# Row maxima over three quarters of the scores, one shift-row matmul a group, and weight maxima by a broadcast matmul

**Profiler page.** How to read it: one execution, slowest core, us unless ns; L and a number is a source line. 1 busy time by engine, 2 the same in 40 slices (tenths; PEclk the granted TensorE clock), 3 DMA queues, 4 the chain that set the end, 5 groups by cost and what they waited for, 6 DMA issues and landing times.

```text
span 908.3 us, 21377 instructions; the slowest of 8 cores (892.2 to 908.3 us)
## 1 busy us (share of the span) xinstructions
PE 752.6 (83%) x8332; PEld 484.9 (53%) x8332; DVE 572.9 (63%) x1343; ACT 461.5 (51%) x940; POOL 372.7 (41%) x374
## 2 busy tenths in 40 slices
PE   0359487889889887798998999899978898999992
PEld 0134254445455444464554555456545557999991
DVE  2668675884788387567867785866735533534446
ACT  2334263665366464566665865676746653323223
POOL 2525442673376263546644773754323430000002
PEclk9979698999899999699999999999989999999997
DMA  8335236466365545365656647544654720300002
GB/s 262 104 102 142 81 91 177 157 184 180 87 186 148 164 120 165 98 181 155 177 161 201 186 122 206 144 143 112 193 179 115 244 74 13 118 1 3 2 2 93
DMA packets 74659, 119.72 MB, mean 132 GB/s; under 512 B 26176, under 2 KB 37440, under 8 KB 72512
## 3 DMA queue, kind: packets, MB, share of 16 engines
q1 hardware_dynamic: 74560, 118.37, 44.2%
HBM read 75.28 MB, written 14.74 MB: 99 GB/s over the span
## 4 chain that ended last, share of the span: by engine, by line
PE 54%; DVE 15%; issue 10%; DMA 7%; SPq 6%; POOL 5%; ACT 3%; DVEq 0%; POOLq 0%; ACTq 0%
PE ps L747 41%; SPq L623 5%; PE ps L824 4%; PE ps L873 4%; PE ps L855 2%; POOL pt L1236 2%; DMA piece<-in_w_ff 2%; DVE m L1416 2%; DVE unmaxed L1409 1%; DMA moments<-moments_dram 1%; POOL xn L1229 1%; DVE mxall L1415 1%; DMA xs<-in_x_nat 1%; DVE stats L1288 1%; PE ps L836 1%
## 5 line engine op out<-in xcount | busy, mean ns | idle before, releaser
L1236 POOL TENSOR_TENSOR pt<-p,pt 128x512 f16<-128x512 f32 (+7 forms) x256 | 198.2, 781 | 289.0 <-ACT p L1051 280.8
L747 PE MATMUL ps<-xn,w_in 128*128 128x512 f16 (+1 forms) x1152 | 222.7, 341 | 12.7 <-issue 9.5
L1409 DVE CUSTOM_DVE_ANT_0 unmaxed<-ps,mask_q 128x512 bf16<-128x512 f32 x256 | 170.6, 687 | 96.1 <-PE ps L824 95.8
L747 PE MATMUL ps<-w_in,xn 128*128 128x512 f16 x768 | 191.0, 387 | 0.2 <-DVE kstage L1391 0.2
L1048 ACT ACTIVATE pt<-ps,exp_scale 128x512 f16<-128x512 f32 (+7 forms) x256 | 129.1, 504 | 119.6 <-PE ps L857 119.6
L747 PEld LDWEIGHTS ps<-xn,w_in 128*128 128x128 f16 x1152 | 94.4, 102 | 89.3 <-issue 22.5
L1051 ACT ACTIVATE p<-ps,exp_scale 128x512 f32<-128x512 f32 (+7 forms) x256 | 129.4, 506 | 20.4 <-POOL pt L1236 20.4
L873 PEld LDWEIGHTS ps<-v,pt 128*128 128x128 f16 x2048 | 95.4, 98 | 60.0 <-POOL pt L1236 10.6
L824 PE MATMUL ps<-ks,qs 96*128 96x512 f16 x256 | 98.8, 391 | 26.6 <-DVE mx L1409 20.9
L747 PEld LDWEIGHTS ps<-w_in,xn 128*128 128x128 f16 x768 | 74.0, 99 | 78.6 <-issue 6.7
L873 PE MATMUL ps<-v,pt 128*128 128x65 f16 x2048 | 105.7, 194 | 11.5 <-POOL pt L1236 10.0
(11 more groups left out here) (126 smaller groups left out, 926.0 us busy)
## 6 DMA issues: line engine op xcount, KB each, us to landing
ks<-kstage SPq DMA_DIRECT2D x384, 64.0 KB, 2.0
piece<-in_w_ff SPq DMA_DIRECT2D x64, 256.0 KB, 3.9
xt<-in_x_t SPq DMA_DIRECT2D x26, 512.0 KB, 4.1
xs<-in_x_nat SPq DMA_DIRECT2D x24, 512.0 KB, 5.7
ff_dram<-piece_parts SPq DMA_DIRECT2D x32, 256.0 KB, 3.4
moments<-moments_dram SPq DMA_DIRECT2D x7, 1024.0 KB, 7.2
pt<-in_x_nat SPq DMA_DIRECT2D x8, 512.0 KB, 7.7
xn<-ff_dram SPq DMA_DIRECT2D x4, 1024.0 KB, 10.1
```

The lines of the kernel that those rows point to most:

```text
L747: last = nc.tensor.matmul(out, lhs(x, e), rhs(y, e), start=start and e == 0 and k == 0, stop=stop and e == EC - 1 and k == len(PASSES) - 1 ...
L1236: nc.gpsimd.tensor_tensor(pt_v[:, u, 1, :, u * OWN:NQ], p32[:, count % 2, :, 0:NQ - u * OWN], pt_v[:, u, 0, :, u * OWN:NQ], ALU.subtract). ...
L1409: nc.vector.tensor_tensor_reduce(unmaxed[:, count % 2], ps[:, MAXB + count % 2, :], mask_q[:, half * HALF:(half + 1) * HALF], 1.0, MASKED, ...
```

**Old kernel.**

| | before |
|---|---|
| median of the runs | 909.11 us |
| the profiled execution: span of its slowest core | 908.3 us (the other cores 892.2 to 905.8 us) |
| TensorE busy, whole span | 752.6 us (83%) |
| VectorE / ScalarE / GpSimd busy | 572.9 / 461.5 / 372.7 us |
| 0 to 110 us: TensorE / VectorE / GpSimd busy | 48.6 / 67.4 / 44.0 us |
| 160 to 740 us, 29 groups: TensorE / VectorE / ScalarE / GpSimd busy | 514.9 / 400.1 / 350.5 / 298.7 us |
| 740 to 908 us: TensorE busy | 148.4 of 168 us |
| VectorE's mask and maximum of a 128x512 chunk | 687 ns, x256 |

**Computes.**

```python
# B, T, E, H, D = 8, 1024, 512, 16, 32
def attention(query, key, value, w_in, w_out):          # causal self attention of layernorm(x)
    q, k, v = split heads of einsum('bte,fe->btf', query, w_in)
    scores = einsum('bhqd,bhkd->bhqk', q / sqrt(D), k)
    scores = where(causal, scores, -inf)
    attn = softmax(scores)
    return einsum('btf,ef->bte', einsum('bhqk,bhkd->bhqd', attn, v), w_out)

def ffn(x, ...):                                        # recurrence over the 8 batches as time steps
    ft = sigmoid(xt @ wf.T + c @ uf.T + bf); it = sigmoid(...); gt = tanh(...)
    c = ft * c + it * gt
    return tanh(x @ wo.T + c_final @ uo.T + bo)

x = x + attention(layernorm(x), ...)
x = x + ffn(layernorm(x), ...)
```

**Modification.** The chunks of a group go from 8 to 6. Query rows 64 to 127 alone can see the keys 512 to 1023, so the late halves of two heads are computed as two 64-row matmuls into the two halves of one bank, read by one VectorE instruction, and moved (two copies of 64x2) into the start values of the four early chunks. `max_parts` goes from four to two instructions. The two parts of each of four heads' maxima are held in 8 of 32 rows, so that one matmul writes them; it writes them into the scores' bank instead of a work bank, and ScalarE copies them to all four heads. The constant rows of the keys then select the two rows of their head, so they are filled by a GpSimd copy instead of a memset. The maximum of each weight over the partitions goes through a matmul with the identity and a VectorE maximum instead of GpSimd's `partition_all_reduce`, and a `pow` is put among the constants.

```diff
+LATE = NQ // 2
+CHUNKS = HG // 2 + HG
...
-MADE_FIRST, MADE_SHIFTS, MADE_ONES, MADE_ZEROS, MADE_ALL = 7, (8, 10, 11), 9, 12, 13
+MADE_SELECT, MADE_FIRST, MADE_SHIFTS, MADE_ONES, MADE_ZEROS, MADE_ALL = 11, 12, (13, 15, 16), 14, 17, 18
+
+MAX_AT = {1: (0,), 2: (1, 2), 3: (3,), 4: (4,), 5: (5,)}
+FIRST_MAX_AT = {2: (0, 1), 3: (2, 3), 4: (4, 5)}
...
         add("weight_tops", r)
+        add("weight_turn", r)
         add("weight_split", r)
...
-            maxima = [("max_chunk", n + 1, 2 * (u - 2) + k) for k in range(2)] if n + 1 < GROUPS and 2 <= u <= 5 else []
+            maxima = [("max_chunk", n + 1, k) for k in MAX_AT.get(u, ())] if n + 1 < GROUPS else []
...
+            elif not tops and unit_index(n, u) == scale_at - SCALE_LATER + 1:
+                add("piece_turn")
...
-        if stage in ("first_turn", "queries", "max_rows", "heads_turn", "project_out", "ln2_turn", "output_x", "output_c") or \
+        if stage in ("weight_turn", "first_turn", "queries", "heads_turn", "project_out", "ln2_turn", "piece_turn", "output_x",
+                     "output_c") or \
                 stage in ("keys", "values_in") and at[-1] == 1:
...
-        mx = sb("mx", [P, 2, HG], F32)
+        mx_late = sb("mx_late", [P, HG // 2], F32)
+        mx_from = sb("mx_from", [P, HG], F32)
         mxall = sb("mxall", [P, HG], F32)
-        m32 = sb("m32", [P, HG], F32)
-        mparts = sb("mparts", [P, HG, D], F16)
+        mparts = sb("mparts", [P, D], F16)
+        row_select = sb("row_select", [P, HG], F32)
...
+
+        def rows_bank(n):
+
+            return ps[3 * D:P, SCB + unit_index(n, 0) % 2, 0:NQ]
+
+        def spread(column):
+
+            return column.bitcast(BF16)[:, 1:2].broadcast_to([P, P])
 
...
+            def weight_turn(r):
+
+                use = USE["weight_turn", r]
+                first, last = ROUNDS[r]
+                take(use)
+                pe.wait_ge(made, MADE_FIRST)
+                pe.wait_ge(w_top, last)
+                for i in range(first, last):
+                    at = (i - first) * P
+                    turned_top = nc.tensor.matmul(work(use)[:, at:at + P], spread(top[:, i:i + 1]), identb[:, :],
+                                                  start=i == first, stop=i == last - 1, skip_group_check=True)
+                turned_top.then_inc(work_ready, 1)
+
+            def piece_turn():
+
+                use = USE["piece_turn",]
+                take(use)
+                pe.wait_ge(ff_topped, 1)
+                nc.tensor.matmul(work(use)[:, 0:P], spread(ff_top[:, :]), identb[:, :], start=True, stop=True
+                                 ).then_inc(work_ready, 1)
+
             def max_chunk(n, k):
 
                 b, g = divmod(n, NG)
-                h, half = divmod(k, 2)
-                count = n * 2 * HG + k
+                count = n * CHUNKS + k
                 if k == 0:
                     pe.wait_ge(k_stacked, 16 * STACK_DMAS * (n + 1))
                     pe.wait_ge(q_stacked, 16 * STACK_DMAS * (b + 1))
                 if count >= 2:
                     pe.wait_ge(max_read, count - 1)
-                nc.tensor.matmul(ps[:, MAXB + count % 2, :], qs[0:3 * D, b % 2, g, h, :],
-                                 ks_v[0:3 * D, n % K_SLOTS, h, half * HALF:(half + 1) * HALF],
-                                 start=True, stop=True).then_inc(max_ready, 1)
+                if k < HG // 2:
+
+                    for half in (1, 0):
+                        h = 2 * k + 1 - half
+                        late = nc.tensor.matmul(ps[half * LATE:(half + 1) * LATE, MAXB + count % 2, :],
+                                                qs[0:3 * D, b % 2, g, h, LATE:NQ], ks_v[0:3 * D, n % K_SLOTS, h, HALF:T],
+                                                start=True, stop=True, tile_position=(0, half * LATE), skip_group_check=True)
+                    late.then_inc(max_ready, 1)
+                else:
+                    h = k - HG // 2
+                    nc.tensor.matmul(ps[:, MAXB + count % 2, :], qs[0:3 * D, b % 2, g, h, :],
+                                     ks_v[0:3 * D, n % K_SLOTS, h, 0:HALF], start=True, stop=True).then_inc(max_ready, 1)
 
             def max_rows(n):
 
-                use = USE["max_rows", n]
-                take(use)
                 if n == 0:
                     pe.wait_ge(made, MADE_FIRST)
+                else:
+                    pe.wait_ge(exp_done, unit_index(n, 0) - 1)
                 pe.wait_ge(max_split, n + 1)
-                for h in range(HG):
-                    last = nc.tensor.matmul(work(use)[3 * D:P, h * NQ:(h + 1) * NQ], mparts[:, h, :], ident16[:, :],
-                                            start=h == 0, stop=h == HG - 1, tile_position=(0, 3 * D),
-                                            skip_group_check=True)
-                last.then_inc(work_ready, 1)
+                nc.tensor.matmul(rows_bank(n), mparts[:, :], ident16[:, :], start=True, stop=True,
+                                 tile_position=(0, 3 * D), skip_group_check=True).then_inc(rows_ready, 1)
...
 
             def max_rows(n):
                 b, g = divmod(n, NG)
-                use = USE["max_rows", n]
-                filled(use)
-                nc.scalar.activation(qs[3 * D:P, b % 2, g], work(use)[3 * D:P, :].rearrange("p (h q) -> p h q", h=HG),
+                act.wait_ge(rows_ready, n + 1)
+                nc.scalar.activation(qs[3 * D:P, b % 2, g], rows_bank(n).unsqueeze(1).broadcast_to([D, HG, NQ]),
                                      ACT.Copy).then_inc(max_in, 1)
 
...
-                nc.gpsimd.memset(mparts[:, :, :], 0.0).then_inc(made, 1)
-                pool.wait_ge(made, 5)
-                for tile in (ident16, identb):
-                    nc.gpsimd.affine_select(out=tile[:, :], in_=tile[:, :], compare_op=ALU.not_equal, fill=1.0, base=0,
-                                            pattern=[[-1, P]], channel_multiplier=1).then_inc(made, 1)
+                nc.gpsimd.memset(mparts[:, :], 0.0).then_inc(made, 1)
+                nc.gpsimd.memset(mx_from[:, :], MASKED).then_inc(made, 1)
+                nc.gpsimd.memset(row_select[:, :], 0.0).then_inc(made, 1)
+                pool.wait_ge(made, 7)
+                nc.gpsimd.tensor_tensor(var_eps[:, :], eps[:, :], power[:, :], ALU.pow).then_inc(made, 1)
+                nc.gpsimd.affine_select(out=identb[:, :], in_=identb[:, :], compare_op=ALU.not_equal, fill=1.0, base=0,
+                                        pattern=[[-1, P]], channel_multiplier=1).then_inc(made, 1)
+                for j in range(HL):
+
+                    if j:
+                        pool.wait_ge(made, MADE_SELECT - 1)
+                    nc.gpsimd.affine_select(out=row_select[:, :], in_=row_select[:, :], compare_op=ALU.not_equal,
+                                            fill=SHIFT_ROW, base=-(3 * D + j), pattern=[[-HL, HG]],
+                                            channel_multiplier=1).then_inc(made, 1)
+                nc.gpsimd.affine_select(out=ident16[:, :], in_=ident16[:, :], compare_op=ALU.not_equal, fill=1.0, base=0,
+                                        pattern=[[-1, P]], channel_multiplier=1).then_inc(made, 1)
                 shift_rows(0)
 
             def shift_rows(slot):
 
 
                 pool.wait_ge(made, MADE_SHIFTS[slot] - 1)
-                if slot == 1:
-                    pool.wait_ge(w_all, 2)
                 if slot == 2:
-                    pool.wait_ge(w_all, len(ROUNDS))
-
                     pool.wait_ge(w_done, 3)
-                nc.gpsimd.memset(ks_v[3 * D:P, slot], SHIFT_ROW).then_inc(made, 1)
+                nc.gpsimd.tensor_copy(ks_v[3 * D:P, slot], row_select[3 * D:P, :].unsqueeze(2).broadcast_to([D, HG, T])
+                                      ).then_inc(made, 1)
                 pool.wait_ge(made, MADE_SHIFTS[slot])
...
-            def weight_tops(r):
-
-                first, last = ROUNDS[r]
-                pool.wait_ge(w_top, last)
-                nc.gpsimd.partition_all_reduce(all_top[:, first:last], top[:, first:last], P, POOL_MAX).then_inc(w_all, 1)
...
-            def piece_reduce():
-                pool.wait_ge(ff_topped, 1)
-                nc.gpsimd.partition_all_reduce(ff_all[:, :], ff_top[:, :], P, POOL_MAX).then_inc(ff_reduced, 1)
...
+            def weight_turn(r):
+                first, last = ROUNDS[r]
+                use = USE["weight_turn", r]
+                filled(use)
+                nc.vector.tensor_reduce(all_top[:, first:last],
+                                        work(use)[:, 0:(last - first) * P].rearrange("p (i n) -> p i n", n=P), AX_X, ALU.max
+                                        ).then_inc(w_all, 1)
+
...
-                h, half = divmod(k, 2)
-                count = n * 2 * HG + k
+                h = k - HG // 2
+                count = n * CHUNKS + k
                 if count == 0:
                     dve.wait_ge(masks_made, 2)
+                    dve.wait_ge(made, MADE_FIRST)
```

(63 more changed lines are left out.)

**Forecast.** The prediction took a chain through small GpSimd steps to bound the start, and TensorE's work and waits the groups. 909 - 16 (start) - 25 (waits) - 9 (shift rows) + 3 (reappearing waits) = 862; likeliest 860 us, range 842 to 883.

**Outcome.** The kernel now needs 3.1% less time.

The changed kernel takes 881.24 us at the median (880.21 to 882.4), against 909.01 us of the kernel before beside it: the ratio is 0.9693, 95% interval 0.9662 to 0.9724, or 28 us less. In some executions of any kernel one half of the cores runs at a lower granted clock and the time is some per cent longer: the medians here are over all executions, the ratios over those without this. The profiled execution has a span of 880.2 us on its slowest core.

A forecast was written before the change was run, and what follows sets the result against it.

The forecast's parts named there:

- The start, forecast at 16 us: Chain before the first group: 23.5 us of GpSimd pauses around reductions over partitions mostly go; about 16 us of gain stay.
- the one pause that was still expected: Start chain: with no reduction over partitions left and one pow put first, only one GpSimd pause remains, beside the loads.
- The feared loss in the constant rows: Start: the shift rows' copy may be slower than the memset and take some of the gain; no separate size.
- 25 us from shorter waits in the groups: Groups: of TensorE's 40.2 us of waits at shift rows and chunks, 25 us go through fewer chunks and VectorE instructions.
- the prediction's three terms for them: Groups: 25 us from shorter waits and 9 us from cheaper shift rows, less 3 us for waits that reappear.
- The shift rows, forecast at 9 us: Groups: one matmul instead of four (0.61 us) saves about 0.3 us in each of 29 groups, 9 us.
- The 3 us for waits that would reappear: Groups: GpSimd, ScalarE and transfers have room, but some waits reappear on them, adding 3 us.

**Why the total was near and the groups' terms were wrong.**

**Main cause of the outcome.** The 28 us (ratio 0.9693) came from moving the reductions over partitions off GpSimd, and from nothing else that can be measured. With all of them given back and the rest of the change kept, the kernel took 911.2 us, ratio 1.0011 (0.9968 to 1.0054) to the kernel before. The start gained 16.9 us (mean of eight cores, first shift-row matmul, which opens the groups, at 89.9 instead of 106.8 us). The single reduction in the middle of the groups, given back alone, cost 13.5 us of the groups and took the ratio to 0.9863. The new way of finding the row maxima brought nothing in this form: what it gave, its own two small copies took back.

**The start, forecast at 16 us: right.** The prediction read 23.5 us of unexplained pauses in the chain, each at a change of GpSimd between a reduction and an ordinary operation, and took off a third for loads and VectorE's order. The first shift-row matmul came 16.9 us earlier. GpSimd's configuration instructions show that these were changes of this kind: in the kernel before they stand at seven places of the trace (1.7, 5.9, 18.5, 49.8, 75.0, 353.6 and 359.6 us on its slowest core), in the changed kernel at one (1.2 us), on all eight cores. So not even the one pause that was still expected was left in the chain. The feared loss in the constant rows did not come: the copy took 3.59 us where the memset took 3.51 us. What holds the start now is in part new: in its chain SyncE issues twelve transfers one behind the other, from 54.93 to 62.53 us.

The Trainium skill (GPSIMD Engine Reference, section Instruction dispatch) says that the first call of freshly loaded GpSimd code pays a load of about 6 us with no visible instruction. The trace agrees in front of the reduction in the groups, where GpSimd stood 5.79 us with a configuration instruction at 353.6 us; the 7.50 us behind it, before its next subtraction, are more than that.

**What the prediction left out: the same pause in the groups.** It treated the reductions as a matter of the start. The kernel before has one more, at 359.22 us, and its own waits showed it: one wait of 9.6 us of TensorE for GpSimd's low part of the probabilities. The prediction did not name this wait. Giving the reduction back cost 13.5 us, of which TensorE's wait for GpSimd's low part is 8.9 us (average over the cores); that the pipeline of exponential, subtraction and value matmul has to fill again afterwards would explain the rest, but this is only argued.

**The step that failed: 25 us from shorter waits in the groups.** The prediction said that TensorE's waits at the shift rows for the parts of the maxima and at the chunks for a free bank would mostly go, and that the one for the residual addition would partly move. On average over the eight cores the first fell from 23.9 to 14.5 us, the second did not fall (19.6 us before, 21.1 us after), and the third went altogether (15.3 us). The time did not follow, because the change also put two copies of 64x2 elements on VectorE between the late chunks (keys 512 to 1023) and the early ones of each group. They took 753 and 580 ns on average, and VectorE's busy time in the groups stayed at 433 us though a quarter of its chunks was gone. The prediction counted two short instructions fewer at the end of a group and nothing for the two new ones. Without the copies the kernel took 862.0 us and the groups 22 us less; with the same moves made by a reduction over one element, 862.9 us and again 22 us less, and then the wait for a free bank was 11.5 us. Even so the groups' forecast was too high. With the cheap moves the groups are 32.0 us shorter than before (590.0 for 622.0 us), and 13.5 us of that is the reduction's, so by this estimate the new maxima are worth about 18.5 us, where the prediction's three terms for them come to 31 us (25 + 9 - 3).

**Why the copies were slow: shown, not only argued.** A copy from SBUF to SBUF ended when GpSimd's running instruction ended (406.92 and 406.90 us), the next copy with GpSimd's next instruction. So it is on all eight cores: each of the 319 copies of more than 300 ns ended within 60 ns of the end of a GpSimd instruction, and the 143 copies that met none took 161 to 168 ns. The reduction over one element, in the same place and order, took 148 to 154 ns in all 512 cases, beside a running GpSimd instruction too.

The Trainium skill (SBUF — State Buffer, section Who interferes with whom) says that copies can take the port pair that VectorE shares with GpSimd, that the one who comes second is fully blocked, and that a `tensor_reduce` never contends for it on trn2. The run agrees in each of these points that it touches. Whether it is the copy's reading or its writing that was held was not tried.

The kernel before had the same loss and its profile showed it: the four small instructions on 128x4 elements that made the parts of the maxima took 47.6 us of VectorE in the groups, one of them 578 ns at the mean where it took 169 to 172 ns with GpSimd at rest. The two that are left still take 325 and 429 ns at the mean in the changed kernel, and no run tried a cheaper form of them.

**The shift rows, forecast at 9 us: mis-sized.** The 0.61 us that the prediction took for four matmuls in the chain was the longest case; mostly they took 0.38 to 0.40 us, and one takes 0.23 us. That is about 0.15 us in each of 29 groups, some 4 us, by the traces; no run isolated it.

**The 3 us for waits that would reappear: the right place, the wrong size.** The wait for the next group's keys rose from 3.8 to 26.6 us on average over the cores, as the first late chunk moved from unit 2 to unit 1. That looks like the culprit, and by itself it isn't: with the chunks put back into units 2 to 5 this wait fell to 7.9 us, the waits for VectorE rose from 40.6 to 54.0 us in its place, and the groups were 7 us longer (5 us without two cores whose granted clock was lower). With the cheap moves the wait was still 19.3 us and the kernel 18 us faster.

**The total.** 860 us was forecast with a range of 842 to 883, and 881.2 us was measured. That the range held is luck. The groups gave 10.2 us where 31 were forecast, and these 10.2 are a gain of 13.5 us that was left out and about 18.5 us from the maxima, less 22 us that the copies took.

**What stays open.** The changed kernel with that late reduction back has groups of 625.3 us against 622.0 us before, so the maxima's change may even have cost a little; 3 us is inside the scatter of the cores. Whether sharing a bank is worth its two moves once they are cheap is not settled either: eight unshared chunks took 0.9556 (0.9469 to 0.9644), shared ones with cheap moves 0.9514 (0.9448 to 0.9579), though the groups of the traced executions were 598.1 and 590.0 us.

**What to carry to other kernels.**

Look for every place of an instruction before pricing its removal: a pause of the same kind that appears once in the steady part can be worth nearly as much as four at the start (13.5 and 16.9 us here). Price a tiny new SBUF-to-SBUF instruction on VectorE by the longest instruction that GpSimd may be running beside it, not by its elements, and if it stands in a chain, write it in a form that the trace shows at its least duration. Compare waits over all cores, as the slowest core of one kernel need not stand for that of the other (4.8 us there, 14.5 us on average). A new long wait is where an engine now stands, not by itself what the kernel is short of; move it and see whether the time follows.

**What the runs showed of the hardware.**

- A copy of 64x2 float32 elements took 161 to 168 ns with GpSimd at rest and up to 2.36 us beside a GpSimd instruction; a reduction over one element of the same data took 148 to 154 ns in both cases.
- VectorE's multiplication of 128x1024 float32 elements, both inputs in SBUF, took 1206 to 1222 ns with GpSimd at rest and up to 3.3 us beside a GpSimd instruction. In the changed kernel 115 of its 224 executions on the eight cores met one, in the kernel before 47.
- One reduction over partitions of 0.38 us stopped GpSimd for 5.8 us in front and 7.1 to 7.5 us behind it. With no such reduction in the program its configuration instructions stood at the start alone.
- Two 64-column matmuls of 512 elements each into the two halves of one bank ran together, but not for the price of one: they start 3 to 4 ns apart, each is recorded with about 0.4 us and the pair with 0.41 us, and the next matmul of TensorE starts 0.34 us after them (median of 62 pairs), where it starts 0.22 us after a single chunk of 128 columns. The Trainium skill (TensorEngine Tiling (Array Packing), section Key Properties) says that different tiles can execute in parallel, and this pair agrees. TensorE's timeline after:

```profile
97.75 0.41 PE L868 MATMUL ps<-ks,qs 96*64 96x512 f16 x2
98.09 1.47 PE L767 MATMUL ps<-xn,w_in 128*128 128x512 f16 x6
```
